# Linear attention with transposed context: fp32 scores in row tiles and fp32 masked scores streamed through column tiles, in place of bf16 high and low parts

**Profile.** One profiled execution on the slowest core, in us unless ns is written; L12 is line 12 of the kernel. 1 busy time (PEld: TensorE's weight loads), 2 busy tenths in 40 slices (PEclk: granted clock), 3 DMA queues, 4 the chain that ended last, 5 costly groups with the idle time before them and its releaser, 6 DMA issues. The chain is left out here.

```text
span 1075.7 us, 31881 instructions
## 1 busy us (share of the span) xinstructions
PE 888.2 (83%) x9024; PEld 571.0 (53%) x9064; DVE 827.1 (77%) x1993; ACT 660.3 (61%) x1506; POOL 832.6 (77%) x928
## 2 busy tenths in 40 slices
PE   4888898988989989899898967997989889898900
PEld 2656565665665656566566632554555546455500
DVE  4599888988898888988888964876868677685625
ACT  4667777777776777767777744554545445454408
POOL 6778788787887888878878752878787787888754
PEclk9997666666676676766767657999989899998955
DMA  0030000000000000000010001334343343423355
GB/s 28 22 99 19 23 27 16 21 26 21 27 16 21 27 21 27 16 21 27 16 32 16 24 13 39 56 31 60 31 63 56 34 58 30 59 26 33 31 117 220
DMA packets 66892, 41.55 MB, mean 39 GB/s; under 512 B 14666, under 2 KB 64588, under 8 KB 66844
## 3 DMA queue, kind: packets, MB, share of 16 engines
q0 software_dynamic: 23040, 10.50, 10.7%
q1 hardware_dynamic: 43804, 30.46, 9.4%
HBM read 19.68 MB, written 21.25 MB: 38 GB/s over the span
## 5 line engine op out<-in xcount | busy, mean ns | idle before, releaser
L619 POOL DMA_INDIRECT acc<-eo,idx x160 | 266.8, 1667 | 82.0 <-issue 67.7
L547 POOL TENSOR_TENSOR am<-am 128x512 bf16<-128x512 f32 x192 | 247.1, 1306 | 74.9 <-ACT am L1131 71.7
L728 DVE TENSOR_TENSOR am<-bank,tri 128x512 f32<-128x512 f32 x256 | 171.3, 681 | 36.2 <-PE bank L1358 33.6
L1220 ACT ACTIVATE sil<-bank 128x512 f32<-128x512 f32 (+1 forms) x160 | 95.2, 595 | 124.0 <-PE bank L1508 118.6
L1131 ACT ACTIVATE am<-am 128x512 bf16<-128x512 f32 x256 | 157.5, 623 | 18.0 <-DVE am L728 15.9
L949 DVE TENSOR_TENSOR am<-sil,bank 128x512 f32<-128x512 f32 (+1 forms) x160 | 108.4, 683 | 41.9 <-ACT sil L1220 41.1
L1358 PE MATMUL bank<-qkT 32*128 32x128 bf16 x1024 | 132.1, 291 | 2.6 <-DVE am L728 1.6
L1212 ACT ACTIVATE gh<-am 128x512 bf16<-128x512 f32 (+1 forms) x160 | 99.7, 623 | 50.0 <-DVE am L949 49.2
L1507 PE MATMUL bank<-xdl,wh 128*128 (+1 forms) x280 | 107.9, 385 | 10.9 <-issue 5.9
L1506 PE MATMUL bank<-xdh,wh 128*128 (+1 forms) x240 | 92.3, 384 | 24.2 <-DVE am L949 24.1
L1376 PE MATMUL bank<-vh,am 128*128 128x9 bf16 x1024 | 101.9, 171 | 7.8 <-DVE s L746 3.6
(11 more groups left out here) (164 smaller groups left out, 2292.2 us busy)
## 6 DMA issues: line engine op xcount, KB each, us to landing
wst<-w SPq DMA_DIRECT2D x24, 192.0 KB
xT<-x_t SPq DMA_DIRECT2D x32, 128.0 KB, 2.1
x<-x SPq DMA_DIRECT2D x32, 128.0 KB, 2.1
acc<-x SPq DMA_DIRECT2D x32, 128.0 KB, 1.8
xdh<-acc SPq DMA_DIRECT2D x8, 512.0 KB, 4.1
out<-xdh SPq DMA_DIRECT2D x8, 512.0 KB, 2.8
acc<-eo,idx POOLq DMA_INDIRECT x160, 3.3
acc<-zrow SPq DMA_DIRECT2D x1, 1280.0 KB, 6.9
```

The lines of the kernel that those rows point to most:

```text
L547: g.tensor_tensor(am_hl[:, 1, r, :, :], am32[:, r, :, :], am_hl[:, 0, r, :, :], ALU.subtract)\
L619: g.indirect_dma_start(out=acc, out_offset=bass.IndirectOffsetOnAxis(ap=idx[:, par, c * SUB + s:c * SUB + s + 1], axis=0), in_=eo[:, cpar, ...
L728: v.tensor_tensor(am32[:, r, :, :], p_sc[r % 2][:, :].rearrange("p (j t) -> p j t", j=J), m, ALU.mult).then_inc(yv, 1)
```

**Timings so far.**

| | us |
|---|---|
| time, median of 3 runs (lowest to highest) | 1079.84 (1076.57 to 1082.31) |
| profiled execution, span | 1075.7 |
| busy over the span: PE, PEld, DVE, ACT, POOL | 888.2, 571.0, 827.1, 660.3, 832.6 |
| score matmuls (L1358), busy over the span | 132.1 |
| context matmuls (L1376, the other two of each three overlap with it) | 101.9 |
| setup on POOL before its first work on data (L436 to L453) | 0.8 to 5.3 |

**Task.**

```python
qkv = x @ w_qkv.T + b_qkv
q, k, v = split_into_heads(qkv)                       # 16 heads of 8
q_prime = elu(q) + 1.0
k_prime = elu(k) + 1.0
kv_cumsum = cumsum(einsum('bhtd,bhte->bhtde', k_prime, v), axis=2)
context = einsum('bhtd,bhtde->bhte', q_prime, kv_cumsum)
norm = einsum('bhtd,bhtd->bht', q_prime, cumsum(k_prime, axis=2))
out = context / (norm[..., None] + 1e-6)
x = layernorm(x + out @ w_out.T + b_out)
x = layernorm(x + moe(x))                             # softmax router, top 2, capacity, 8 experts
```

**Change tried.**

- Queries and keys come out of their projection with channels on partitions, so that no stacked copies and no transposes of them are made. A float32 copy of the keys for each of the four ranks r within a group of 32 channels (`kz`) has the channels of the other heads zeroed, by GpSimd.
- The norm is worked out ahead of the scores: a scan of the keys along tokens on VectorE, a product with the queries on GpSimd, a matmul with `head_of`, a reciprocal, a broadcast copy on GpSimd and two transposes on TensorE. The queries are scaled by it (`qn`).
- Scores are float32 matmuls of 32 rows, with four neighbours on the four row groups and in four banks. In three of the four banks a bf16 matmul with the identity first writes -3e38 over the masked places, and ScalarE empties the bank with Relu; the fourth is masked by VectorE.
- Masked scores stay float32 and are the moving operand of float32 matmuls whose stationary operand is the values of one head, padded with zeros to 32 columns; four neighbours write four groups of 32 output partitions. The context comes out transposed and goes to the projection without a transpose.
- The transposed input is read one sequence further ahead; the one-hot matrix has two buffers; dispatch and the query and key projection share one PSUM bank; the setup on GpSimd gets more steps.

```diff
@@ -209,18 +209,17 @@
         cnmr = sb("cnmr", [P, 2, ROWS_C])
 
         bank = [ctx.enter_context(nc.psum_tensor(f"bank{i}", [P, 512], fp32)) for i in range(8)]
-        p_qkv = bank[0]
-        p_tr = bank[2][:, :].bitcast(bf16).rearrange("p (s t) -> p s t", s=8)
-
-
-        p_sc = [bank[3], bank[4]]
-        p_ctx = bank[5][:, 0:2 * H * DV].rearrange("p (h q) -> p h q", h=2)
-        p_state = bank[5][:, 2 * H * DV:3 * H * DV]
-        p_y = bank[6]
-        p_z = bank[7]
-        p_d = bank[1]
-
-
+        p_qk = bank[0]
+        p_d = bank[0]
+        p_v = bank[1][:, 0:2 * C]
+        p_kn = bank[1][:, 2 * C:3 * C]
+        p_z = bank[1]
+        p_den = bank[2][:, 0:2 * H]
+        p_y = bank[2][:, 0:2 * C]
+        p_rT = bank[2][:, 2 * C:2 * C + T]
+        p_ctx = bank[3][:, 0:T]
+        p_S = bank[3][:, T:T + P]
+        p_sc = bank[4:8]
...
+            link(g.memset(rank[:, :], 0.0))
+            for j in range(J):
+                link(g.affine_select(out=rank[:, :], in_=rank[:, :], compare_op=ALU.not_equal, fill=1.0,
+                                     base=-DZ * j, pattern=[[-DH, R]], channel_multiplier=1))
+            for j in range(J):
+                for d in range(1, DH):
+                    link(g.affine_select(out=rank[:, :], in_=rank[:, :], compare_op=ALU.not_equal, fill=1.0,
+                                         base=-DZ * j - d, pattern=[[-DH, R]], channel_multiplier=1))
+            link(g.memset(vz[:, :, :, :, :, :], 0.0))
+            link(g.memset(ones32[:, :], 1.0))
+            link(g.memset(same_head[:, :, :], 1.0))
+            link(g.affine_select(out=same_head[:, :, :], in_=same_head[:, :, :], compare_op=ALU.is_ge, fill=0.0,
+                                 base=0, pattern=[[-DH, H], [0, DH]], channel_multiplier=1))
+            link(g.affine_select(out=same_head[:, :, :], in_=same_head[:, :, :], compare_op=ALU.is_ge, fill=0.0,
+                                 base=DH - 1, pattern=[[DH, H], [0, DH]], channel_multiplier=-1))
+            link(g.tensor_copy(head_of[:, :], same_head[:, :, 0]))
             link(g.memset(tri[:, :], 1.0))
             link(g.affine_select(out=tri[:, :], in_=tri[:, :], compare_op=ALU.is_ge, fill=0.0, base=0,
                                  pattern=[[1, P]], channel_multiplier=-1))
             link(g.tensor_copy(trib[:, :], tri[:, :]))
-            link(g.memset(head_mask[:, :, :, :], 1.0))
-            link(g.affine_select(out=head_mask[:, :, :, :], in_=head_mask[:, :, :, :], compare_op=ALU.is_ge,
-                                 fill=0.0, base=0, pattern=[[0, J], [-32, R], [0, DV]], channel_multiplier=1))
-            link(g.affine_select(out=head_mask[:, :, :, :], in_=head_mask[:, :, :, :], compare_op=ALU.is_ge,
-                                 fill=0.0, base=31, pattern=[[0, J], [32, R], [0, DV]], channel_multiplier=-1))
+            link(g.memset(later[:, :, :], 0.0))
+            link(g.affine_select(out=later[:, :, :], in_=later[:, :, :], compare_op=ALU.is_ge, fill=-3e38, base=0,
+                                 pattern=[[0, J], [1, P]], channel_multiplier=-1))
...
+            def keys_by_rank(b, par):
+
+                pool.wait_ge(xv, n(b, XV, "f"))
+                if since(b, 2):
+                    pool.wait_ge(yt, prev2(b, YT, "sc1"))
+                pool.sem_inc(passed_p, 1)
+                for r in range(R):
+                    g.tensor_scalar(kz[:, par, r, :], feat[:, par, 1, :], rank[:, r:r + 1], 1.0, ALU.mult,
+                                    ALU.mult).then_inc(xp, 1)
...
+            def reciprocals_by_row(b):
+
+                pool.wait_ge(xv, n(b, XV, "rec"))
+                if since(b, 1):
+                    pool.wait_ge(xt, prev(b, XT, "rT"))
+                pool.sem_inc(passed_p, 1)
+                g.tensor_copy(rr[:, :, :, :].rearrange("p c h d -> p (c h) d"),
+                              rec[:, :].rearrange("p (h o) -> p h o", o=1).to_broadcast([P, 2 * H, DH]))\
+                    .then_inc(xp, 1)
...
+            def key_sums(b, par):
+                dve.wait_ge(xv, n(b, XV, "f"))
                 if since(b, 1):
-                    dve.wait_ge(xp, prev(b, XP, f"kl{h}"))
-                v.scalar_tensor_tensor(out=feat[:, h, :], in0=ex[:, h, :], scalar=1.0, in1=p_qkv[:, 0:2 * C],
-                                       op0=ALU.min, op1=ALU.max).then_inc(xv, 1)
+                    dve.wait_ge(xp, prev(b, XP, "qc"))
+                v.tensor_tensor_scan(cum[:, :], ones32[:, :], feat[:, par, 1, :], 0.0, ALU.mult, ALU.add)\
+                    .then_inc(xv, 1)
+
+            def norms(b):
+                dve.wait_ge(xt, n(b, XT, "den"))
+                if since(b, 1):
+                    dve.wait_ge(xv, prev(b, XV, "rec"))
+                v.tensor_scalar(den[:, :], p_den, EPS_ATT, None, ALU.add).then_inc(xv, 1)
+                dve.wait_ge(xv, n(b, XV, "den"))
+                if since(b, 1):
+                    dve.wait_ge(xp, prev(b, XP, "rr"))
+                v.reciprocal(rec[:, :], den[:, :]).then_inc(xv, 1)
+
+            def queries(b, par):
+                dve.wait_ge(xt, n(b, XT, "rT"))
+                if since(b, 2):
+                    dve.wait_ge(yt, prev2(b, YT, "ctx"))
+                v.tensor_tensor(qn[:, par, :], p_rT, feat[:, par, 0, :], ALU.mult).then_inc(xv, 1)
...
+                def mask(c, j):
+
+                    dve.wait_ge(yt, n(b, YT, f"sc{c}"))
+                    if since(b, 1):
+                        dve.wait_ge(yt, prev(b, YT, "ctx" if c else "ctx0"))
+                    m = tri[:, :].rearrange("p (o t) -> p o t", o=1).to_broadcast([P, R, P])
+                    v.tensor_tensor(am[:, c, j, :, :], p_sc[j][:, :].rearrange("p (r t) -> p r t", r=R), m,
                                     ALU.mult).then_inc(yv, 1)
 
...
+                def causal(c, j):
+
+                    act.wait_ge(yt, n(b, YT, f"sc{c}"))
                     if since(b, 1):
-                        act.wait_ge(yt, prev(b, YT, "ctx"))
-                    a.activation(sh[:, :, :], s32[:, :, :], ACT.Copy).then_inc(ya, 1)
-
-                def scores_high(h, r):
-
-                    act.wait_ge(yv, n(b, YV, f"am{h}{r}"))
-                    if h:
-                        act.wait_ge(yt, n(b, YT, f"ctx0{r}"))
-                    elif since(b, 1):
-                        act.wait_ge(yt, prev(b, YT, f"ctx1{r}"))
-                    a.activation(am_hl[:, 0, r, :, :], am32[:, r, :, :], ACT.Copy).then_inc(ya, 1)
+                        act.wait_ge(yt, prev(b, YT, "ctx" if c else "ctx0"))
+                    a.activation(am[:, c, j, :, :], p_sc[j][:, :].rearrange("p (r t) -> p r t", r=R), ACT.Relu)\
+                        .then_inc(ya, 1)
...
+            def norms(b):
+
+                pe.wait_ge(xp, n(b, XP, "qc"))
+                if since(b, 1):
+                    pe.wait_ge(xv, prev(b, XV, "qn"))
+                if since(b, 2):
+                    pe.wait_ge(wv, prev2(b, WV, "res"))
+                for c in range(2):
+                    ins = t.matmul(p_den[:, c * H:(c + 1) * H], qc[:, c * P:(c + 1) * P], head_of[:, :],
+                                   start=True, stop=True)
+                ins.then_inc(xt, 1)
...
+                def scores(c):
+                    pe.wait_ge(xv, n(b, XV, "qn"))
+                    pe.wait_ge(xp, n(b, XP, "kz3"))
+
+                    if c:
+                        pe.wait_ge(yv, n(b, YV, f"e0{QD[0][-1]}"))
+                        pe.wait_ge(ya, n(b, YA, f"e0{QA[0][-1]}"))
+                    elif since(b, 1):
+                        pe.wait_ge(yv, prev(b, YV, f"e1{QD[1][-1]}"))
+                        pe.wait_ge(ya, prev(b, YA, f"e1{QA[1][-1]}"))
+                    for j in QA[c]:
+                        t.matmul(p_sc[j][:, :], identb[:, :], later[:, :, :].rearrange("p r t -> p (r t)"),
+                                 start=True, stop=False, skip_group_check=True)
+                    for r in range(R):
+                        for j in range(J):
+                            ins = t.matmul(p_sc[j][:, r * P:(r + 1) * P],
+                                           kz[DZ * j:DZ * j + DZ, par, r, c * P:(c + 1) * P],
+                                           qn[DZ * j:DZ * j + DZ, par, c * P:(c + 1) * P],
+                                           start=(r == 0 and j in QD[c]), stop=(r == R - 1), skip_group_check=True)
+                    ins.then_inc(yt, 1)
+
+                def state():
+
+                    pe.wait_ge(xa, n(b, XA, "kn"))
+                    if since(b, 1):
+                        pe.wait_ge(ya, prev(b, YA, "cn"))
+                    t.matmul(p_S, kn[:, par, :], vz[:, par, 0, :, :, 0:DH].rearrange("p j r e -> p (j r) e"),
+                             start=True, stop=True).then_inc(yt, 1)
+
+                def context(c):
+
+                    pe.wait_ge(yv, n(b, YV, f"e{c}{QD[c][-1]}"))
+                    pe.wait_ge(ya, n(b, YA, f"e{c}{QA[c][-1]}"))
```

(286 more changed lines are left out.)

382 lines of the change are left out of this document (120 added, 262 removed).

**Effect.** Change in run time: +12.1%.

The kernel became slower: 1211.63 us (median; 1211.27 to 1211.86) against 1079.97 us, a ratio of 1.121 with a 95% interval of 1.118 to 1.124. It reached the time that the prediction gave to the other side (1210 us), but not in the way that was described there.

What follows compares the result with a forecast made beforehand. It took TensorE alone to bound the attention slot, at 16.8 us; 2.3 x 32 = 74 us saved, less 8 us given back by setup and start, led to 1014 us, range 935 to 1125 us.

Steps and rivals of the forecast that it cites:

- What the change leaves to the other engines: Attention slot: with low parts, masks and copies gone and new work added, DVE has 11 us, ACT 8, POOL 6.
- What TensorE has to do: Attention slot: bf16 scores, contexts (7.3 us) and transposes go, float32 matmuls (5 to 7) and masks (2) come; about level, 16 us.
- So TensorE alone sets the slot: Attention slot: with much work taken off the other engines, only TensorE bounds the slot, estimated at 16.8 us.
- the one stall of 1.86 us: Attention slot before the change: TensorE loses 1.86 us to GpSimd's stacked copies; this was to go.
- With fewer stalls some of the half-clock time should come back: Middle of the attention slot: TensorE, at half clock before, regains some of that time; included in the 16.8 us slot.
- The strongest way to the other side: Attention slots: float32 matmuls or weight loads overlap only partly, TensorE needs 4 us more, half clock stays: 1210 us; slower 0.26.
- Start: Before the slots: GpSimd's setup, 5 us longer at least, and a longer chain at the start give back 8 us.

**Why the prediction was wrong.**

The main cause of the slowdown: TensorE, which works its queue in order, stands 6.3 us of a 22.9 us slot (100 to 550 us of the trace) where it stood for 2.1 us of 19.3 before, and the long waits are also followed by work at half clock. The longest wait, 2.5 us a slot, comes from a PSUM bank that the router's logits share with the value projection, which must stand until ScalarE has read the logits. With the logits in another bank, and all work left as it was, the kernel took 1073.75 us in place of 1211.63; with one VectorE product also placed earlier in its queue, 1023.17 us, against 1079 before.

- **What the change leaves to the other engines: right.** The forecast was 11 us of work a slot for VectorE, 8 for ScalarE and 6 for GpSimd; the trace shows 9.8, 8.5 and 6.2.
- **What TensorE has to do: right.** Four float32 matmuls on four tiles were taken to run at once, 5 to 7 us a slot in all; they cost 6.5 us by the profile. Sixteen score matmuls take 1.10 us at full clock, 69 ns each, where a float32 projection of 128 columns takes 220 to 280 ns from start to start: 3.2 to 4.1 times as fast. The Trainium skill, TensorE: Matmul & The Clock Gate, section Measured speedup vs the span model, has a measured speedup of 3.07 for four row tiles with 512 columns; the trace, with 128 columns in float32, roughly agrees (3.2 to 4.1). Masks by matmul were put at 2 us and cost 62.6 / 32 = 2.0. Busy time was forecast as level, about 16 us, and is 16.6 at a mean granted clock of 0.74 (13.5 us at 0.93, in the run with two waits cut).
- **"So TensorE alone sets the slot": the step that failed.** From the fall of the other engines the prediction concluded that no one would keep TensorE waiting; it removed the one stall of 1.86 us that it saw, added none, and forecast a slot of 16.8 us. The slot takes 22.9 us, with 6.3 us of waiting. A light engine can answer late: the answer stands behind older items of its queue (1.15 of the 2.53 us of the longest wait), and the round trip has a length of its own (the other 1.38 us). The prediction counted the work of each engine and never walked the new queue of TensorE from wait to wait, though the diff shows the pairs: dispatch and the query projection on one bank, the values and the router on another, six dispatch steps through one bank. The waits for the features (dispatch behind the query projection), for the logits, for the dispatch information and for the emptied dispatch bank measure 1.25, 2.53, 1.87 and 0.62 us in one slot.
- **"With fewer stalls some of the half-clock time should come back": the premise failed for the same reason.** The stalls did not become fewer. The mean clock did rise, from 0.66 to 0.74, but TensorE's busy time fell by 0.6 us a slot only, and the slot's longest wait is followed by 6 us at 0.72. With 36 useless matmuls put into that wait the kernel took 1147.02 us, and the scores behind them 1.10 us in place of 2.02. The Trainium skill, TensorE: Matmul & The Clock Gate, section What's actually happening, says that "the default state is throttled, and activity releases the throttle"; the run with the filler agrees (a mean of 0.90, and 1.00 where the scores behind the filler run). The half clock behind the wait is why taking it out was worth 4.5 us a slot and not 2.5: 1.7 us less idle, as other waits grew, and 2.8 us less for the same instructions. How much half clock follows a wait is not settled: the kernel before, with 2.1 us of idle time a slot, had 0.66, and one wait of 1.86 us in it was followed by some 10 us at half clock.
- **The strongest way to the other side: the right time for the wrong reason.** It was a rival in the prediction, which had the float32 matmuls overlap only in part, with 4 us more of TensorE's work a slot, and gave 1210 us. The 3.55 us that a slot grew are idle time, not work; the number agrees by chance.
- **Start: mis-sized.** The longer setup and the longer chain at the start were put at 8 us in all, with GpSimd's setup 5 us longer at least. GpSimd begins its first work on data at 21.0 us in place of 6.8, and the first scores come 20.7 us later. But a setup that brought them 16.2 us earlier gained 4 us only, so what the late start costs in the end stays open: the slots then took 0.27 us longer, at a clock of 0.71, for a reason that was not found out.
- **The masks by matmul and ScalarE's part of the masking are not the cause.** With all score banks masked and emptied by VectorE the kernel took 1200.33 us: 1.1 us less work a slot on TensorE, 0.6 us more waiting.

**What to carry to other kernels.**

When a change lightens all engines but one, do not stop at the sums of work: walk the new instruction order of that engine, mark at each wait where the answer stands in the other engine's queue, and add the gaps. A PSUM bank that two stages share can be such a wait; moving one small tile to a bank that is free at that time was worth 138 us here. Price a wait on TensorE at its length plus the half clock that the trace shows behind it, and try it with filler matmuls: if these make the kernel faster, the wait costs more than its length.

**What the runs showed of the hardware that was not expected.**

- With waits of 0.6 to 2.6 us, 6.3 us in 22.9, the mean granted clock was 0.74; with one of them gone it was 0.89, with this one gone and another shortened 0.93, and with it filled by useless matmuls 0.90. The sum of the idle time does not give the clock: it was 0.66 in the kernel before, with 2.1 us in 19.3, and 0.71 with the shorter setup, with 5.9 us in 23.2. The same instructions kept TensorE busy 16.6 us a slot in the changed kernel, 13.7 with the logits in another bank, and 13.5 with the dispatch information also placed earlier.
- Float32 matmuls with 32 columns of weights on four groups of output partitions also run together: 16 of them took 0.90 us at full clock (326.53 to 327.43 us in the run with the filler), 56 ns each, where one float32 matmul of the projection took 220 to 280 ns.
- A step of GpSimd on a tile of 128 x 4 cost 0.36 us in the setup ((8.02 + 2.18) / 28), and 28 of them took 10.2 of the 21.0 us ahead of GpSimd's first work on data.
